# Two graph layers on 128 small graphs: turns written out, layer norm and bias adds moved within a turn, W1 scales from ScalarE's sums, relation rows multiplied earlier

## The edit

All 16 turns are written out for each engine, without a loop, so that every semaphore is waited for at a constant value. In each turn the first layer norm of turn t+2 moves to an earlier place on VectorE, ScalarE and GpSimd, and the masks and degrees of turn t+1 to a later one on VectorE. VectorE does `off_edge_weights` and `fusion` ahead of most of the adds of tile 0. GpSimd adds the bias for turn t+1 at the end of turn t, after that turn's `Fn`, and its `low_h` waits for the shifted scores. `att_job` goes chunk by chunk with one wait each. The load of x for turn t+3 is issued in turn t. In the start, the three largest values of `w1s` on VectorE become three sums of absolute values on ScalarE; `rows_job` moves ahead of the first `att_job`; some waits on the low halves of the W1 weights are split. Context is cut, and a line of three dots marks where.

```diff
         rel_in, b3_in, s_bias, s_rows = sem("rel_in"), sem("b3_in"), sem("s_bias"), sem("s_rows")
-        s_mask = sem("s_mask")
+        s_mask, s_wsum = sem("s_mask"), sem("s_wsum")
         mxT_full, v_mcol, v_diag, mall_full = sem("mxT_full"), sem("v_mcol"), sem("v_diag"), sem("mall_full")
...
         bias_bank = bank[4][:, 0:D]
-        rows_bank = bank[4][0:64, 0:D]
+        rows_bank = bank[5][0:64, 0:D]
         def mxT_bank(k):
...
         block = ctx.enter_context(nc.Block())
-        def turns(eng, body, last):
-            body(Turn(0, 0))
-            body(Turn(0, 1))
-            with eng.Fori(1, ST // 2 - 1) as it:
-                body(Turn(it, 0))
-                body(Turn(it, 1))
-            body(Turn(ST // 2 - 1, 0))
-            last(Turn(ST // 2 - 1, 1))
+        def turns(body):
+            for k in range(ST):
+                body(Turn(0, k))
         def graph(g):
...
             load(Turn(0, 1))
+            for to, v in ((WrTs, wr), (relL, rel), (rows_b, rows_in)):
+                sp.dma_start(to[:], v).then_inc(r_in, 16)
             for k in range(3):
...
             sp.dma_start(W3s, w34[2]).then_inc(w34_in[2], 16)
-            for to, v in ((WrTs, wr), (relL, rel), (rows_b, rows_in)):
-                sp.dma_start(to[:], v).then_inc(r_in, 16)
             load_adj(Turn(0, 1), 0)
...
                 more2 = not is_last(t, 2)
-                if more2:
-                    sp.wait_ge(g_xb, t.count(4, 4))
-                    load(t.plus(2))
                 sp.wait_ge(v_h2_lo, t.count(4, 2))
...
                 for i in range(TILES):
+                    if i == 2 and not is_last(t, 3):
+                        sp.wait_ge(g_xb, t.plus(1).count(4, 4))
+                        load(t.plus(3))
                     wait(sp, v_out, t.count(4, i + 1))
...
             transpose(hTp, hn[:, 1], slice(0, TILES), hT_in)
-            turns(sp, turn, turn)
+            sp.wait_ge(g_xb, 4)
+            load(Turn(0, 2))
+            turns(turn)
             for par in range(2):
...
                 more, more2 = not is_last(t, 1), not is_last(t, 2)
-                if isinstance(t.it, int) and t.index == 0:
-                    pool.wait_ge(s_bias, 1)
-                x1_free(t)
-                for i in range(TILES):
-                    add_bias(t, i)
                 if more:
...
                         join_hT(c)
+                if more2:
+                    norm0(t.plus(2))
                 for i in range(TILES):
...
                 if more2:
-                    norm0(t.plus(2))
+                    pool.wait_ge(v_a, t.plus(1).count(3, 3))
                     low_h(t.plus(2))
+                if more:
+                    pool.wait_ge(v_Fn, t.plus(1).count(1, 1))
+                    x1_free(t.plus(1))
+                    for i in range(TILES):
+                        add_bias(t.plus(1), i)
             pool.wait_ge(consts_ready, 1)
...
             low_h(Turn(0, 0))
-            turns(pool, turn, turn)
+            pool.wait_ge(s_bias, 1)
+            x1_free(Turn(0, 0))
+            for i in range(TILES):
+                add_bias(Turn(0, 0), i)
+            turns(turn)
         @block.scalar
...
                         high_weight(name, w1s[:, k], w1_in[k], 2 + k, s_W1_hi)
+                if more2:
+                    norm0(t.plus(2), 0)
+                    norm0(t.plus(2), 1)
                 norm1(t, 0)
+                if more2:
+                    high_h(t.plus(2), 0)
                 norm1(t, 1)
-                if isinstance(t.it, int) and t.index == 0:
-                    act.wait_ge(rows_full, 1)
-                    nc.scalar.activation(rows[:], rows_bank, ACT.Copy).then_inc(s_rows, 1)
+                if more2:
+                    high_h(t.plus(2), 1)
                 norm1(t, 2)
...
                     exp_scores(n)
-                if more2:
-                    norm0(t.plus(2), 0)
-                    norm0(t.plus(2), 1)
                 if more:
                     exp_fusion(n)
-                if more2:
-                    high_h(t.plus(2), 0)
-                    high_h(t.plus(2), 1)
                 if more:
...
             copy_scores(first)
+            act.wait_ge(rows_full, 1)
+            nc.scalar.activation(rows[:], rows_bank, ACT.Copy).then_inc(s_rows, 1)
+            for k in range(3):
+                act.wait_ge(w1_in[k], 16)
+                nc.scalar.activation(w_lo[("WadjT", "WrevT", "WselfT")[k]][:], w1s[:, k], ACT.Abs,
+                                     accum_out=mx[:, 2, k:k + 1]).then_inc(s_wsum, 1)
             exp_scores(first)
...
             copy_af(first)
-            turns(act, turn, turn)
+            turns(turn)
         @block.vector
...
                     split_yz(t, k)
-                    if start and k == 1:
-                        scales_w1()
                 if start:
                     low_weight("W3T", W3s, 1, (s_W3_hi, 1), v_W3_lo)
-                if more:
-                    masks(n)
+                if more2:
+                    norm0_stats(m)
                 if start:
...
                     low_weight("WadjT", w1s[:, 0], 2, (s_W1_hi, 1), v_W1_lo)
+                if more2:
+                    norm0_shift(m)
                 residual0(t, 0)
...
                 norm1_shift(t, 2)
-                if more:
-                    degrees(n)
                 if start:
...
                     low_weight("WselfT", w1s[:, 2], 4, (s_W1_hi, 3), v_W1_lo)
-                if more2:
-                    norm0_stats(m)
-                if more:
+                if more:
+                    masks(n)
+                    degrees(n)
                     shift_scores(n)
-                if more2:
-                    norm0_shift(m)
                 for q in range(4):
...
                     weights(n)
+                    off_edge_weights(n)
                 result_self(t, 0)
+                if more:
+                    fusion(n)
                 result_adj(t, 0)
-                if more:
-                    off_edge_weights(n)
                 result_rev(t, 0)
-                if more:
-                    fusion(n)
                 result(t, 1)
...
             split_fa(first, B_FT, s_fT_hi, slice(0, P), v_fT_lo)
-            for k in range(3):
-                dve.wait_ge(w1_in[k], 16)
-                absmax(mx[:, 2, k:k + 1], w1s[:, k], AX.XY, v_mx)
+            largest(2)
             split_fa(first, B_AT, s_af_hi, slice(P, 2 * P), v_af_lo)
-            largest(2)
-            turns(dve, turn, turn)
+            scales_w1()
+            turns(turn)
         @block.tensor
...
             def att_job(t):
-                pe.wait_ge(s_tT, t.count(3, 3))
                 pe.wait_ge(g_hT, t.count(3, 3))
-                for i in range(TILES):
-                    for c in range(C):
+                for c in range(C):
+                    pe.wait_ge(s_tT, t.count(3, c + 1))
+                    for i in range(TILES):
                         for g in range(2):
...
                             last = nc.tensor.matmul(ps(B_ATT)[graph(g), i * N:(i + 1) * N], tT[:, c, rows], hT[:, c, rows],
-                                                    start=(c == 0), stop=(c == C - 1))
+                                                    start=(c == 0 and i == 0),
+                                                    stop=(c == C - 1 and i == TILES - 1))
                 last.then_inc(att_full, 1)
...
                 yz_job(t, 0)
-                if start:
-                    spread_largest(2)
                 yz_job(t, 1)
...
                     x1_job(t, i)
-                    if start and i == 1:
-                        rows_job()
                 pe.wait_ge(v_h2_lo, t.count(4, 2))
...
                     pe.wait_ge(s_tT, n.count(3, 2))
-                if start:
-                    pe.wait_ge(s_rows, 1)
                 agg_job(t, 0)
...
                     att_job(n)
+                pe.wait_ge(v_agg_lo, t.count(8, 4))
                 if start:
-                    pe.wait_ge(v_W1_lo, 3)
-                    pe.wait_ge(v_rank, 2)
-                pe.wait_ge(v_agg_lo, t.count(8, 4))
+                    pe.wait_ge(v_W1_lo, 1)
                 adj_job(0)
+                if start:
+                    pe.wait_ge(v_W1_lo, 2)
                 rev_job(0)
...
                     pe.wait_ge(s_sc, n.count(1, 1))
+                if start:
+                    pe.wait_ge(v_rank, 2)
                 rank_job(t, 0)
                 rank_job(t, 1)
+                if start:
+                    pe.wait_ge(v_W1_lo, 3)
                 self_job(t, 0)
...
             transpose_largest(1, 3)
+            rows_job()
             att_job(first)
...
             fT_job(first)
+            pe.wait_ge(s_wsum, 3)
+            pe.wait_ge(v_W34_lo, 3)
+            transpose_largest(2, 3)
             af_job(first)
-            pe.wait_ge(v_W34_lo, 3)
-            transpose_largest(2, 6)
-            turns(pe, turn, turn)
```

(10 more changed lines are left out.)

## The program it belongs to

```
x: (128 graphs, 64 nodes, 384) f32;  adj: (128, 64, 64), 0 or 1, about 6% ones

h = relu(layernorm(x));  x = x + layer0(h, adj)
h = relu(layernorm(x));  x = x + layer1(h, adj, rels=adj)

layer0:  att   = (h W1.T + b1) (h W2.T + b2).T / 28
         dia   = softmax over edges of att
         prior = softmax over edges of 6*adj        (uniform over the edges)
         fus   = softmax over edges of dia * prior
         g1    = (fus h) W3.T + b3
         off   = softmax over non-edges of att
         g2    = (off g1) W4.T + b4
         result g1 + g2

layer1:  ctx = (adj (h Wadj.T + badj)) / deg + (adj.T (h Wrev.T + brev)) / rdeg + h Wself.T + bself
         rel = relation rows of E times Wr, Wrr, weighted by deg and rdeg, plus br*deg, brr*rdeg
         result ctx + rel
```

## Baseline

| what | value |
|---|---|
| median of 3 runs | 783.37 us (781.17 to 783.62) |
| the profiled execution | 782.64 us, span 780.8 us, mean granted TensorE clock 0.989 |
| TensorE (PE) busy | 741.1 us, 95% of the span |
| VectorE (DVE) busy | 621.2 us, 80% |
| ScalarE (ACT) busy | 365.1 us, 47% |
| GpSimd (POOL) busy | 254.5 us, 33% |

### Its profile

One profiled execution on the slowest core, in us unless ns is written; L12 is line 12 of the kernel. 1 busy time (PEld: TensorE's weight loads), 2 busy tenths in 40 slices (PEclk: granted clock), 3 DMA queues, 4 the chain that ended last, 5 costly groups with the idle time before them and its releaser, 6 DMA issues.

```text
span 780.8 us, 17479 instructions
## 1 busy us (share of the span) xinstructions
PE 741.1 (95%) x6461; PEld 455.3 (58%) x6461; DVE 621.2 (80%) x1524; ACT 365.1 (47%) x645; POOL 254.5 (33%) x269
## 2 busy tenths in 40 slices
PE   8887999999999999999999999999999999999888
PEld 5454655656566565655656555665656556565545
DVE  6887969788696978879697886969788796978654
ACT  5654446364444536444454644455464445544230
POOL 2331422416142331615233151523316152333010
PEclk9989999999999999999999999999999999999989
DMA  9613223435232343423134342322434332232121
GB/s 321 177 42 75 51 80 75 130 75 126 53 84 71 74 128 74 128 58 92 53 72 128 74 128 58 92 66 61 126 74 128 70 81 63 62 88 43 41 41 40
DMA packets 123758, 68.31 MB, mean 87 GB/s; under 512 B 99408, under 2 KB 120400, under 8 KB 123728
## 3 DMA queue, kind: packets, MB, share of 16 engines
q1 hardware_dynamic: 123728, 67.91, 34.5%
HBM read 30.93 MB, written 12.58 MB: 56 GB/s over the span
## 4 chain that ended last, share of the span: by engine, by line
PE 60%; DVE 27%; issue 8%; ACT 3%; POOL 1%; DMA 1%; DVEq 1%; POOLq 0%; ACTq 0%
PE bank L1104 46%; PE bank L1177 5%; PE bank L1200 4%; DVE st L737 4%; DVE yz_lo L902 3%; DVE Fn L858 2%; DVE An L843 2%; PE bank L1215 2%; DVE a L820 1%; DVE amax L822 1%; PE bank L1150 1%; DVE a L816 1%; ACT h2n L604 1%; DVE x L891 1%; DVE esum L830 1%
## 5 line engine op out<-in xcount | busy, mean ns | idle before, releaser
L487 POOL TENSOR_TENSOR rstd<-ve,minus_half 128x1 f32<-128x1 f32 (+1 forms) x80 | 69.3, 866 | 356.0 <-DVE ve L800 271.2
L604 ACT ACTIVATE h2n<-x,nmr,rstd 128x384 f16<-128x384 f32 x64 | 45.1, 704 | 133.0 <-DVE nmr L805 132.9
L1177 PE MATMUL bank<-WselfT_hi,h2Tp 128*128 128x384 f16 x384 | 101.9, 327 | 0.0
L498 POOL TENSOR_TENSOR hn<-h,hn 128x384 f16<-128x384 f32 x60 | 62.7, 1073 | 90.3 <-ACT hn L567 90.3
L1104 PE MATMUL bank<-hTp,G_hi 128*128 128x512 f16 x288 | 86.5, 382 | 1.1 <-DVE hTp L755 1.1
L792 DVE SCALAR_TENSOR_TENSOR x<-bank,down,x 128x384 f32<-128x384 f32 x64 | 39.3, 614 | 52.1 <-PE bank L1104 52.0
L669 ACT ACTIVATE yz_hi<-bank 128x256 f16<-128x256 f32 (+1 forms) x128 | 51.9, 488 | 58.5 <-PE bank L1215 58.5
L650 ACT ACTIVATE yz_hi<-bank 128x512 f16<-128x512 f32 x96 | 48.9, 614 | 51.9 <-PE bank L1200 51.9
L1104 PE MATMUL bank<-WadjT_hi,yz_hi 128*128 128x384 f16 x192 | 63.7, 332 | 9.9 <-DVE yz_lo L902 5.1
L507 POOL TENSOR_TENSOR x<-xin,bias 128x384 f32<-128x384 f32 x64 | 66.2, 1064 | 12.1 <-ACT bias L726 12.1
L896 DVE SCALAR_TENSOR_TENSOR yz_lo<-bank,yz_hi 128x512 f16<-128x512 f32 x96 | 59.0, 681 | 13.0 <-ACT yz_hi L650 13.0
(11 more groups left out here) (174 smaller groups left out, 1693.6 us busy)
## 6 DMA issues: line engine op xcount, KB each, us to landing
xin<-in_x SPq DMA_DIRECT2D x16, 768.0 KB, 4.6
out<-x SPq DMA_DIRECT2D x64, 192.0 KB, 2.0
adj_l<-in_adj_lay SPq DMA_DIRECT2D x32, 256.0 KB, 3.9
adj_n<-in_adj_nat SPq DMA_DIRECT2D x32, 128.0 KB, 2.4
w1s<-in_w SPq DMA_DIRECT2D x3, 576.0 KB, 11.7
x<-in_w SPq DMA_DIRECT2D x3, 384.0 KB, 5.3
h2n<-in_w SPq DMA_DIRECT2D x1, 576.0 KB, 7.5
yz_lo<-in_w SPq DMA_DIRECT2D x1, 576.0 KB, 8.3
```

The source lines that it names most:

```text
L487: nc.gpsimd.tensor_tensor(rstd[:, ln, part], ve[:, ln, part], minus_half[:, part], ALU.pow).then_inc(signal, 1)
L498: nc.gpsimd.tensor_tensor(hn[:, t.par, i, 1], h0[:, i], hn[:, t.par, i, 0], ALU.subtract).then_inc(g_h_lo, 1)
L604: nc.scalar.activation(h2n[:, i, 0], x1[:, t.par, i], ACT.Relu, bias=nmr[:, 1, i:i + 1], scale=rstd[:, 1, i:i + 1]).then_inc(s_h2_hi, 1)
L1177: last = nc.tensor.matmul(ps(B_SELF[i], D), lhsT, rhs, start=False, stop=(k == len(g) - 1))
```

## Expected

The prediction took TensorE to bound the kernel, busy 607.24 of 625 us in the middle stretch. From 783.4 us it took 13 us for the turns and 5 us for the start, giving 765.4; it predicted 765.5 us, range 757 to 775.

## Timing with the edit

New time over old: 0.9861, so faster.

| what | before | changed |
|---|---|---|
| median | 783.23 us (781.17 to 783.62, 4 runs) | 771.26 us (771.09 to 772.14, 4 runs) |
| ratio | | 0.9861, 95% interval 0.984 to 0.9883 |
| the profiled execution | 782.64 us, span 780.8 us | 772.14 us, span 770.3 us |
| TensorE busy | 741.1 us | 738.8 us |
| VectorE busy | 621.2 us | 608.3 us |

A forecast was written before the change was run, and what follows sets the result against it.

The forecast's parts named there:

- the turns: In the 16 turns, shorter waits of TensorE for tT and Fn plus small gaps on VectorE were to save 13 us together.
- tile 0's last add: On VectorE in each turn, this add ends later and TensorE needs its bank, so 5 us of Fn's 6.7 was counted.
- The start: Before and in the first turn, shorter waits for the W1 maxima and WselfT_lo and a better clock: 5 us in all.
- The chunk-wise scores: In att_job on TensorE, two thirds of the matmuls need only earlier chunks, hiding about 6 us of waits for tT.
- Fn comes sooner: On VectorE, Fn passes two result adds of 0.6 us each and GpSimd stays off it; 5 us of 6.7 counted.
- Constant waits: In the written-out turns, semaphore waits at constant values shorten the small gaps on VectorE: 2 us more.
- The wait for the maxima: In the start, TensorE's wait of 3.0 us for the maxima of W1 halves to some 1.5 us.
- WselfT_lo and the clock: In the start, the 3.9 us wait goes, with part of the low clock (about 1.3 us); 3.5 us counted.
- The strongest way to the other side: Instruction fetch or the moved layer norm stalls each of 15 turns by 1.5 us: about 788 us; slower given 0.04.

## Review

### Why the prediction held in direction and range, and where its steps missed

The forecast was 765.5 us within 757 to 775 us; the changed kernel takes 771.26 us after 783.23 us. Direction and range held. The step that failed is the turns, forecast at 13 us and measured at 5.0 us; the term that was mis-sized is tile 0's last add. The start was forecast at 5 us and measured at 5.1, and that this sum fits is luck, as its parts below show. In what follows, An and Fn are the softmax weights that VectorE makes for the next turn, and agg is the sum over neighbours in layer 1, which it splits into halves.

**Main cause.** Of the 10.5 us between the two profiled executions (the medians differ by 12.0), 5.1 us come from the start, where turn 0 took 49.8 us after 55.3, and 5.0 us from the turns behind it. In the kernel before these alternated between a short one of 44.87 us and a long one of 45.91 us, in which TensorE waited 1.03 us for Fn; in the changed kernel all take 44.98 us. The kernel before with the changed start alone took 772.58 us: it has the shorter turn 0, and its long turns are gone too. What the turns could have given beyond that was held back by one order on VectorE. With the adds of tile 0 put back ahead of Fn, and all else as changed, each turn took 43.94 us and the kernel 755.65 us, 15.6 us less than the changed kernel's 771.26.

**"Tile 0's last add comes later and TensorE needs its bank, so 5 us of 6.7."** The mechanism was right and its price wrong: 1.7 us was allowed, the list of waits showed 12.0 us (14 times 0.86), and taking it away gave 15.6 us, 1.04 us a turn. The trace of before held what was needed. In a short turn of it the add (L891) ended at 407.4 us and `rev_job(2)`, which wants its bank, started at 408.3 us: a slack of 0.9 us. In front of that add were put about 1.8 us of VectorE's time (zm, fsum, frec and Fn, 0.42, 0.42, 0.18 and 0.76 us). Of these 0.5 us came back, mostly because An ran clear of GpSimd, so that the add ended 1.3 us later in the turn; and TensorE, rid of the wait for tT and of small gaps, came for it 0.6 us earlier. 1.3 and 0.6 less 0.9 is the 1.0 us that each turn then lost. The prediction set 1.7 us against what came later by the swap, without reading that slack.

**"The chunk-wise scores hide the wait for tT, about 6 us."** By itself it gives nothing: the kernel before with that edit alone took 783.59 us beside 783.36. TensorE reached the next thing that hangs on VectorE, the low half of agg, as much earlier as it had gained, and waited there (5.1 us grew to 12.8). A wait that is short and repeated in every turn is not a gain until the next wait behind it has slack. In the changed kernel, where VectorE makes agg's low half 0.6 us earlier in the turn (the layer norm of turn t+2 was moved out from in front of its second half), that second wait isn't there, and with the adds ahead as well a turn is 43.94 us, against 44.87. How much of this is the scores', no run tells.

**"Fn comes sooner, its operations no longer beside a busy GpSimd."** Right: An fell from 1.46 or 2.22 to 0.85 us, Fn from 1.48 or 1.56 to 0.76 us, and the wait for Fn from 6.7 to 0.4 us. That was also nearly all of the alternation: the waits for Fn of 1.03 us stood in every other turn only, in which GpSimd began its subtraction 0.03 us ahead of An. But this gain too was only a part of the change's: the kernel before with its turns merely written out lost these waits as well (778.36 us), and so did the one with the changed start alone. The three do not add up; they remove the same 5 or 6 us.

**"Constant waits: 2 us more."** Not seen: with the turns written out alone, a short turn stays 44.87 us. Nor does the loop's edge cost anything that shows: in the kernel before, VectorE's first instruction behind the branch starts 1.51 us into its turn, and 1.50 us into the turn that has no branch. The Trainium skill's page "Runtime: NRT & Kernel Launch", under "Instruction fetch mechanics", says that a taken branch out of the prefetched window stalls for the fetch of its target; no such stall shows here. What the first turn of each pass does have is 0.10 us of idle time on VectorE ahead of one instruction 25.7 us into the turn (L744; 0.13 us idle where the other turns have 0.03). It makes that turn 44.97 us and not 44.87 where the loop was kept and the long turns had gone; it stands also in turn 2, which the loop enters without a branch back, and its cause is open.

**"The wait for the maxima halves, 1.5 us, and 3.5 us for WselfT_lo and the clock."** The sum was right, 5 us forecast and 5.1 measured, and most of its parts were not. The wait of 3.0 us for the maxima went altogether, but ScalarE's three sums, 1.16 us each and 0.19 us to read each out, stand ahead of the first exponential, which starts 2.0 us later with them: turn 0 begins at 44.1 us with or without the changed start. The wait of 3.9 us for WselfT_lo gave nothing either when it alone was taken away (783.13 us beside 783.68): 3.7 us of waits for agg took its place, as VectorE is 9.3 us of 10 busy there. What shortened turn 0 by 5.4 us, from 55.3 to 49.8, was the clock and work that left it:

- 1.7 us at its begin. In the kernel before, TensorE stood idle for 3.0 us ahead of the turn and ran at the lower level of 1.2 GHz from 44 to 50 us (a granted clock of 0.50; its 512-column matmuls took 634 ns, then 379). The way from the turn's begin to the first W34 matmul took 9.2 us. In the changed kernel the lower level holds from 44.1 to 47.6 us, and the way takes 7.5 us; with the changed start alone it was not there at all (1.00 from 40 to 50 us), and the way took 7.0 us.
- 2.1 us are the relation rows' product, which is now done before the first scores.
- 1.5 us are the clock from 77 to 81 us, after the wait for WselfT_lo: a granted clock of 0.50 in the kernel before, none below 1.00 there in the changed one. From `adj_job(0)` to `adj_job(1)` TensorE took 8.9 us, and in the changed kernel 7.4 us without its wait. This is the part that the prediction had right (about 1.3 us). With the changed start alone it did not come, as TensorE waited 3.1 us for agg at 79 us and the clock was at 0.50 from 80.2 to 83.6 us.

The Trainium skill's page "TensorE: Matmul & The Clock Gate", under "HAM oscillation — how this bites in real kernels", describes gaps between matmuls that let the clock fall. The kernel before agrees, with 3.0 us idle ahead of the one stretch and 3.9 us ahead of the other. The fall at 44.1 us in the changed kernel is less clear: TensorE had idle pieces of 0.5, 0.3 and 0.9 us between 40.9 and 44.4 us, and with the changed start alone it had the same three pieces and the clock stayed at 1.00.

**The strongest way to the other side**, a stall of 1.5 us a turn from instruction fetch or from the layer norm ahead of the residual adds, did not come. The adds of x1 wait for TensorE and not the other way round, and no fetch shows in the waits.

**Open.** What set off the long turns is found, but not its cause. In each of them VectorE stood idle for 0.23 us (0.49 in turn 2) and not 0.12 between the first two adds of tile 0, and An then started 0.03 us after GpSimd's subtraction (0.28 in turn 2) and not 0.09 us before it. This was so in the kernel before and in the two variants of it in which VectorE's instructions were not touched, and not in the two in which they were (the changed start, the turns written out). No run shows what makes the further 0.11 us. Nor were ScalarE's sums and the earlier relation rows tried apart.

### What to carry to other kernels

When an operation is moved ahead of another on an in-order engine, write down both deadlines: what the moved one gains, and how much slack the one behind it had. Here 1.8 us were put in front of an add with 0.9 us of slack, and that order of a few lines cost 15.6 of the 27.6 us between the kernel before and the fastest variant. Before counting a wait as a gain, look for the next wait on the same partner, also among gaps that the list of waits leaves out: an operation that starts 0.05 us after its input ends, turn after turn, is a wait with no idle time to show for it.

### What the runs showed of the hardware

- VectorE and GpSimd hold each other up for whole operations, and the start decides. An of two instructions took 0.84 us alone, 1.46 us when it began 0.09 us before GpSimd's subtraction, 2.22 us when it began 0.03 us after. Even an operation on 4 or 8 elements of each partition pays: rdeg_h took 0.87 us for 0.15, and when it was moved out of the way, rsd took 0.79 us for 0.16, while the reduction esum, which has one input, kept its 0.67 us in between. The Trainium skill says on the page "SBUF — State Buffer", under "SBUF: two separate sides", that a VectorE operation with two SBUF inputs and a GpSimd operation that reads SBUF exclude each other, and that the one that starts first has the ports for its whole instruction; these rows agree, down to the operation with one input.
- A tenth of a microsecond of idle time on VectorE, which turned round the order of two engines, made a difference of 1.04 us in the length of a turn, in every second turn, in the kernel before and in two of its variants (the scores by chunk, the waits split).
- The granted clock in the first 50 us differs between executions of kernels that share the start; each had one profile: two variants with the start of the kernel before had 0.84 from 20 to 30 us where the kernel before had 1.00, and began turn 0 at 45.5 us and not at 44.1. A difference of one microsecond in the start is not to be explained from one profile.
